# A macaron block on one core: POOL's roots for the routers' first two groups, and another order of work in the QKV stage

### What is the reference?

```python
x = x + 0.5 * ffn(layernorm(x))        # mixture of experts: router, top 2 of 8, 256 -> 1024 -> 256, relu
x = x + attention(layernorm(x))        # 16 heads of 16; local window of 64 and 64 global keys, gated
x = x + 0.5 * ffn(layernorm(x))        # the same experts once more

def attention(h):
    qkv = h @ Wqkv + bqkv
    q, k, v = split(qkv)
    gate = sigmoid(h @ Wg + bg)
    out = (1 - gate) * softmax(q k_near^T / 4) v_near + gate * softmax(q k_glob^T / 4) v_glob
    return out @ Wout + bout

def ffn(h):                            # per expert e: the tokens that chose it, weighted by their probability
    probs = softmax(h @ Wr); top 2
    y[idx] += g * (relu(h[idx] @ W1[e]) @ W2[e])
```

### What was edited?

In both routers POOL takes the root of the first two groups by a power, and VectorE's refining step is left out for these two; the first of them comes before POOL's fills in the first router. ScalarE's roots begin with the third group. In the first router VectorE's split of the weights comes before the shifts. In the second router the output weights come in two DMAs and not in sixteen, and TensorE does 20 idle matmuls (`stir`, whose result nobody reads) ahead of the first projection, not 8. In the QKV stage the first two groups' rows are loaded ahead of the biases on SP's queue, and the weights and the later rows on ScalarE's queue; TensorE transposes the next group between the two pairs of query/key chunks, after 32 idle matmuls at the start, and 4 more at the first turn; ScalarE and VectorE have their work in a new order to match.

```diff
-STIR_FIRST, STIR, STIR_FFN = 12, 8, 32
-STIR_LATER = 3
+STIR_FIRST, STIR, STIR_FFN, STIR_TURN = 12, 8, 32, 4
+STIR_LATER, STIR_WOUT = 3, 20
+STIR_QKV = 32
...
         at_hi, at_lo, projected, x_ready = m.sem("at_hi"), m.sem("at_lo"), m.sem("projected"), m.sem("x_ready")
         wout_in, wout_hi, wout_lo = m.sem("wout_in"), m.sem("wout_hi"), m.sem("wout_lo")
         bias_rows = m.sem("bias_rows")
-        WOUT_LOADS = 2 * PAIRS + 1
+        WOUT_LOADS = 3

     def group(ap, g):
         return ap[g * GTOK:(g + 1) * GTOK, :].rearrange("(p j) d -> p j d", j=GROUP)

     def load_projection(eng, k):
-        for j in range(PAIRS):
-            eng.dma_start(wout32[j * HD:(j + 1) * HD, k, :],
-                          weights["wout"][(2 * j + k) * HD:(2 * j + k + 1) * HD, :]).then_inc(wout_in, 16)
+        rows = weights["wout"].rearrange("(j k r) n -> k j r n", k=KD, r=HD)
+        eng.dma_start(wout32[:, k, :], rows[k]).then_inc(wout_in, 16)

     def steps(ahead, step):
...
             for done in spent:
                 pool.sem_clear(done)

+            def first_root(g):
+                pool.wait_ge(ve_ready, g + 1)
+                pool.tensor_tensor(line[g % ROOT_BUFS][:, :, 0], ve[g % 2][:, :], c["power"][:, :],
+                                   ALU.pow).then_inc(power_ready, 1)
...
                 send(g, 0)
                 send(g, 1)

+            first_root(0)
             if first_time:
...
+                first_root(1)
                 set_mask(link, pool, c)
+            else:
+                first_root(1)
             steps(0, step)
             for b in two:
                 pool.wait_ge(list_out[b], list_base + 16 * 2 * GROUP * (GROUPS // 2))
...
             def roots(g):
                 act.wait_ge(ve_ready, g + 1)
                 act.activation(root[g % 2][:, :], ve[g % 2][:, :], ACT.Ln).then_inc(log_ready, 1)
-                act.wait_ge(log_ready, g + 1)
+                act.wait_ge(log_ready, g - 1)
                 act.activation(root[g % 2][:, :], root[g % 2][:, :], ACT.Exp, scale=-0.5).then_inc(rstd_ready, 1)

...
                     keep(g + 1)
                 if exists(g):
                     exponentials(g)
-                if exists(g + 2):
+                if exists(g) and exists(g + 2):
                     roots(g + 2)
...
                 if g > 0:
                     pe.wait_ge(x_ready, g)
                 if g < 2:
-                    stir(psP[0][:, :], STIR)
+                    stir(psP[0][:, :], STIR_WOUT if g == 0 else STIR)
                 pe.wait_ge(at_lo, g + 1)
                 if g == 0:
...

             def shifts(g):
                 b = g % 2
-                link = Chain(dve, refined, 3 * g)
-                dve.wait_ge(rstd_ready, g + 1)
-                link(dve.tensor_tensor(near[b][:, :], ve[b][:, :], root[b][:, :], ALU.mult))
-                link(dve.scalar_tensor_tensor(near[b][:, :], near[b][:, :], -0.5, root[b][:, :], ALU.mult, ALU.mult))
-                link(dve.scalar_tensor_tensor(line[g % ROOT_BUFS][:, :, 0], near[b][:, :], 1.5, root[b][:, :],
-                                              ALU.add, ALU.mult))
+                if g < 2:
+                    dve.wait_ge(power_ready, g + 1)
+                else:
+                    link = Chain(dve, refined, 3 * (g - 2))
+                    dve.wait_ge(rstd_ready, g - 1)
+                    link(dve.tensor_tensor(near[b][:, :], ve[b][:, :], root[b][:, :], ALU.mult))
+                    link(dve.scalar_tensor_tensor(near[b][:, :], near[b][:, :], -0.5, root[b][:, :],
+                                                  ALU.mult, ALU.mult))
+                    link(dve.scalar_tensor_tensor(line[g % ROOT_BUFS][:, :, 0], near[b][:, :], 1.5, root[b][:, :],
+                                                  ALU.add, ALU.mult))
                 dve.scalar_tensor_tensor(line[g % ROOT_BUFS][:, :, 1], mv[g % 2][:, :, 0], -1.0,
                                          line[g % ROOT_BUFS][:, :, 0], ALU.mult, ALU.mult).then_inc(shift_ready, 1)
...
                     attention_low(g + 3)
                 if exists(g):
                     enter(g)
+                if first_time and exists(g):
+                    weights_low(g)
                 if exists(g + 2):
                     shifts(g + 2)
-                if first_time and exists(g):
-                    weights_low(g)
                 if not first_time and exists(g + 3):
                     add_projection(g + 3)
...
     with nc.Block() as block:
         @block.sync
         def _(sp):
-            sp.dma_start(w32[:, :, 0:3 * D], weights["wqkv"].rearrange("(k p) n -> p k n", p=P)).then_inc(w_in, 16)
-            sp.dma_start(w32[:, :, 3 * D:NG], weights["wg"].rearrange("(k p) n -> p k n", p=P),
-                         allow_slow_non_contiguous=True).then_inc(w_in, 16)
+            sp.dma_start(x[0][:, :, :], group(scratch["acc1"], 0)).then_inc(x_in[0], 16)
             sp.dma_start(bias_qk[:, :], weights["bqkv"][0:2 * D].rearrange("(c p) -> p c", p=P),
                          allow_slow_non_contiguous=True).then_inc(w_in, 16)
             sp.dma_start(bias_v[:, :], weights["bqkv"][2 * D:3 * D].partition_broadcast(P)).then_inc(w_in, 16)
             sp.dma_start(bias_g[:, :], weights["bg"].partition_broadcast(P)).then_inc(w_in, 16)
-
-            def load(i, s):
-                i, b = group_turn(i, s)
-                sp.wait_ge(xn_ready[b], i)
-                sp.dma_start(x[b][:, :, :], group(scratch["acc1"], 2 * i + b)).then_inc(x_in[b], 16)
+            sp.dma_start(x[1][:, :, :], group(scratch["acc1"], 1)).then_inc(x_in[1], 16)

             def store(i, s):
...
                 sp.dma_start(group(scratch["gate"], 2 * i + b), gate[b][:, :, :]).then_inc(gate_out[b], 16)

             def step(i, s):
-                if group_exists(i, s + 3):
-                    load(i, s + 3)
                 if group_exists(i, s):
                     store(i, s)
-            group_steps(sp, 3, step)
+            group_steps(sp, 0, step)
             for b in two:
                 sp.wait_ge(qk_out[b], 64 * turns)
...

         @block.scalar
         def _(act):
+            act.dma_start(w32[:, :, 0:3 * D], weights["wqkv"].rearrange("(k p) n -> p k n", p=P)).then_inc(w_in, 16)
+            act.dma_start(w32[:, :, 3 * D:NG], weights["wg"].rearrange("(k p) n -> p k n", p=P),
+                          allow_slow_non_contiguous=True).then_inc(w_in, 16)
...
                                          scale=rstd[b][:, j:j + 1], bias=shift[b][:, j:j + 1])
                 ins.then_inc(xn_ready[b], 1)

+            def load(i, s):
+                i, b = group_turn(i, s)
+                act.wait_ge(xn_ready[b], i)
+                act.nop(nofuse=True)
+                act.dma_start(x[b][:, :, :], group(scratch["acc1"], 2 * i + b)).then_inc(x_in[b], 16)
+
             def high(i, s):
                 i, b = group_turn(i, s)
...
                     ins = act.activation(xT[b][0][:, k, :], psT[k][:, :], ACT.Copy)
                 ins.then_inc(xT_hi[b], 1)

-            def queries_keys(i, s):
+            def queries_keys(i, s, chunks):
                 i, b = group_turn(i, s)
-                act.wait_ge(qk_out[b], 64 * i)
-                for n in range(4):
+                if 0 in chunks:
+                    act.wait_ge(qk_out[b], 64 * i)
+                for n in chunks:
                     act.wait_ge(qk_sum[n % 2], 4 * i + 2 * b + n // 2 + 1)
                     act.activation(qk[b][:, n, 0, :], psQ[n % 2][:, :], ACT.Identity,
...
                 ins.then_inc(exp_ready[b], 1)

             def step(i, s):
-                if group_exists(i, s):
-                    queries_keys(i, s)
+                if group_exists(i, s + 4) and s > -3:
+                    load(i, s + 4)
                 if group_exists(i, s + 1):
-                    high(i, s + 1)
-                if group_exists(i, s + 2):
-                    normalise(i, s + 2)
+                    queries_keys(i, s + 1, (0, 1))
                 if group_exists(i, s):
                     gates(i, s)
-            group_steps(act, 2, step)
+                if group_exists(i, s + 2):
+                    high(i, s + 2)
+                if group_exists(i, s + 1):
+                    queries_keys(i, s + 1, (2, 3))
+                if group_exists(i, s + 3):
+                    normalise(i, s + 3)
+            group_steps(act, 3, step)

         @block.tensor
         def _(pe):
-            pe.wait_ge(w_lo, 1)
             terms = ((0, 0), (0, 1), (1, 0))
+
+            def stir(times):
+
+                for _ in range(times):
+                    pe.matmul(psQ[0][:, :], c["w1"][:, 0, 0, 0:P], c["w1"][:, 0, 0, 0:GTOK], start=True, stop=True)

             def turn(i, s):
...
                                            c["ident"][:, :])
                 ins.then_inc(turned[b], 1)

-            def queries_keys(i, s):
+            def queries_keys(i, s, chunks):
```

(34 more changed lines are left out.)

### Where does the old version spend its time?

The page is one execution under the profiler, slowest core; times in us unless marked ns, Lnnn a source line. Parts: engine busy times, 40 slices in busy tenths (PEclk is TensorE's granted clock), DMA queues, the critical chain, the costliest instruction groups (busy, mean ns, idle before and its releaser), DMA issues. The chain is left out here.

```text
span 2914.7 us, 86760 instructions
## 1 busy us (share of the span) xinstructions
PE 2530.3 (87%) x26651; PEld 2158.5 (74%) x26652; DVE 1711.4 (59%) x4734; ACT 1606.0 (55%) x3519; POOL 1692.5 (58%) x1906
## 2 busy tenths in 40 slices
PE   5549999999998685888888888868848999999998
PEld 4438888888887353777777777756637888888887
DVE  6763333333333585899999999957843333333333
ACT  6733333333343463888889888857723444434433
POOL 5754444444554343688888888845744555544454
PEclk7659999999999898899999999989969999999999
DMA  8524444444444587344444444425514444444444
GB/s 251 187 85 73 76 76 76 76 76 76 75 75 74 148 209 161 88 96 92 102 93 98 96 94 109 94 72 197 183 49 67 76 76 75 76 76 76 75 76 71
DMA packets 583407, 291.64 MB, mean 100 GB/s; under 512 B 404600, under 2 KB 560890, under 8 KB 583036
## 3 DMA queue, kind: packets, MB, share of 16 engines
q1 hardware_dynamic: 518712, 216.33, 30.7%
q0 software_dynamic: 60992, 73.45, 16.8%
q10 hardware_dynamic: 3588, 0.53, 0.1%
HBM read 162.84 MB, written 98.97 MB: 90 GB/s over the span
## 5 line engine op out<-in xcount | busy, mean ns | idle before, releaser
L1197 DVE SCALAR_TENSOR_TENSOR ffn_hT<-ffn_psH,ffn_hT 128x512 f16<-128x512 f32 x544 | 375.8, 691 | 886.1 <-ACT ffn_hT L1159 886.1
L1105 PE MATMUL ffn_psH<-ffn_xT,const_w 128*128 128x256 f16 x6528 | 740.2, 274 | 10.2 <-DMA ffn_xT<-ffn_parts 10.2
L1119 PE MATMUL ffn_psY<-const_w,ffn_hT 128*128 x6528 | 737.6, 273 | 8.3 <-DVE ffn_hT L1197 8.3
L1105 PEld LDWEIGHTS ffn_psH<-ffn_xT,const_w 128*128 x6528 | 641.0, 98 | 88.0 <-issue 11.2
L1119 PEld LDWEIGHTS ffn_psY<-const_w,ffn_hT 128*128 128x128 f16 x6528 | 639.4, 98 | 84.4 <-issue 9.6
L1168 ACT ACTIVATE ffn_y<-ffn_psY,ffn_entry 128x256 f32<-128x256 f32 x272 | 114.0, 470 | 651.6 <-PE ffn_psY L1119 637.9
L1159 ACT ACTIVATE ffn_hT<-ffn_psH 128x512 f16<-128x512 f32 x544 | 324.3, 597 | 219.7 <-PE ffn_psH L1105 215.3
L1925 ACT ACTIVATE att_prob<-att_psS,att_shift 128x192 f32<-128x192 f32 x1024 | 346.7, 421 | 82.8 <-DVE att_probG L1989 80.9
L1711 POOL TENSOR_TENSOR att_probT<-att_prob,att_probT 128x512 f16<-128x512 f32 x320 | 370.6, 1158 | 25.6
L417 POOL DMA_INDIRECT scratch_list<-route_entry,route_slot_i x256 | 246.7, 963 | 158.7 <-issue 93.8
L1861 PE MATMUL att_psT<-const_ident,att_prob 128*128 128x128 f32 x1536 | 265.6, 287 | 45.8 <-DVE att_probT L1996 41.6
(11 more groups left out here) (199 smaller groups left out, 4115.9 us busy)
## 6 DMA issues: line engine op xcount, KB each, us to landing
att_k<-scratch_ks SPq DMA_DIRECT2D x192, 96.0 KB
route_w<-in_L_ffn_W SPq DMA_DIRECT2D x16, 1024.0 KB, 6.0
att_v<-scratch_vs SPq DMA_DIRECT2D x32, 408.0 KB, 3.3
scratch_vs<-qkv_vrow SPq DMA_DIRECT2D x16, 544.0 KB, 4.7
att_v<-scratch_vs SPq DMA_DIRECT2D x32, 272.0 KB, 3.8
att_v<-scratch_vs SPq DMA_DIRECT2D x64, 136.0 KB, 3.6
route_x<-in_L_attn_hidden_states SPq DMA_DIRECT2D x16, 512.0 KB, 7.6
scratch_acc<-in_L_attn_hidden_states SPq DMA_DIRECT2D x16, 512.0 KB, 9.1
```

What stands on the lines that cost most here:

```text
L1105: ins = pe.matmul(psH[f2][:, f * SLOTS:(f + 1) * SLOTS], w1[:, wh, k * FFN + col:k * FFN + col + P], xT[b][:, xh, k, :], start=(k == 0 and ...
L1119: ins = pe.matmul(psY[b][:, h * D:(h + 1) * D], hT[b][hh][:, f, h * P:(h + 1) * P], w2[:, wh, f * D:(f + 1) * D], start=(f == 0 and (wh, h ...
L1197: dve.scalar_tensor_tensor(hT[b][1][:, 2 * f2:2 * f2 + 2, :].rearrange("p f n -> p (f n)"), psH[f2][:, :], 0.0, hT[b][0][:, 2 * f2:2 * f2 ...
```

### How long did it take before?

| what | value |
|---|---|
| time, median of 3 runs | 2917.14 us (2916.94 to 2918.19) |
| profiled execution | 2916.47 us, span 2914.7 us |
| TensorE busy | 2530.3 us (87%) |
| VectorE busy | 1711.4 us (59%) |
| ScalarE busy | 1606.0 us (55%) |
| POOL busy | 1692.5 us (58%) |
| stretch 950 to 1145 us, about the QKV stage | 195.00 us: PE 146.14, DVE 134.54, ACT 102.58, POOL 84.30; PE clock 0.92; DMA 0.73 |
| stretch 1939 to 2125 us, most of the second router | 186.00 us: PE 154.33, DVE 137.53, ACT 116.84, POOL 103.32; PE clock 0.91; DMA 0.54 |

### What did the forecast say?

The prediction took each of three stages to be limited by a loop across engines: QKV 18, first router 14, second router 8, sum 40 us, cut to 38 for new waits. It forecast 2879 us, range 2867 to 2896.

### Did it help?

Run time went down by 1.3%.

The changed kernel takes 2881.34 us (2879.77 to 2882.4) against 2917.66 us for the kernel before on the same chip: ratio 0.9874, 95% interval 0.9863 to 0.9886, so 36.3 us faster. The profiled execution has a span of 2880.3 us against 2914.7 us.

What follows compares the result with a forecast made beforehand.

Steps and rivals of the forecast that it cites:

- The transposes into TensorE's wait: QKV stage: transposes move into TensorE's 1.30 us wait for a PSUM bank; 0.9 us for 15 groups, 13 us.
- The start of the QKV stage: QKV stage start: row load first, shifts ahead of the low weights and a warm clock give 5 us more.
- The low weights ahead of the shifts in the first router: First router: TensorE's copy waits less for low weights; at most 0.7 us a group, 0.7 x 15 = 10 us.
- POOL's issue of the sends: First router: at most 0.7 us a group can go before POOL's sends are the bound.
- The start of the first router: First router start: 4 us gained without two pairs of table loads.
- The second router: Second router: two large DMAs for output weights, warmer clock and POOL's roots bring the first send forward by 8 us.
- the sends would then run nearly back to back: Second router: after the earlier first send, the sends follow each other nearly without gaps; no size of its own.
- The warm clock there: Second router: the warmer clock is one of three causes of the 8 us earlier first send; no separate size.
- POOL's roots there: Second router: POOL's roots are one of three causes of the 8 us earlier first send; no separate size.
- its two large terms: First router 14 us (10 plus 4) and QKV stage 18 us (13 plus 5).
- 2 us were taken off for new waits: Whole kernel: some of the 40 us sum will be met by new waits, so 38 us.
- The feared loss: QKV stage: VectorE's low parts come late, group grows 10.3 to 13 us, 43 us lost, 2938 us; slower 0.03.

### Why was the prediction right in sum and wrong in the second router?

The forecast was 2879 us, 38 us less; measured were 2881.34 us, 36.3 us less. The main cause of the gain is the QKV stage's shorter group, 10.26 us before and 9.26 us after, 14 us in 14 groups, and it takes two parts of the change at once: the new order of the engines' work, and the loads of the rows on ScalarE's queue and not on SP's.

- **The transposes into TensorE's wait (forecast 13 us).** The size came out at 14.0 us, in part by luck. Ten of the fourteen groups took 8.7 to 9.0 us, about 1.4 us less than before and not the 0.9 us forecast; the other four took 9.4 to 12.6 us, and in each of them ScalarE waited 1.4 to 2.9 us for stores, which the forecast did not have. With the same QKV code in three kernels that ran on one chip there was less of such waiting: the mean group took 8.88 to 9.01 us and the stage 170.2 to 170.6 us, not 175.64. The reason given, that the transposes move into the 1.3 us in which TensorE waited for a PSUM bank, was only half of it. With the old order of TensorE, ScalarE and VectorE put back together and all else as changed, the group took 10.57 us and the stage 195.0 us. With the new order and the rows loaded from SP's queue again, it took 10.24 us, the stage 190.8 us and the kernel 2896.25 us, against 2879.83 us beside it. Neither part shortens the group; both together do. A load that has to wait for the stores of the group before it was issued 8.2 us after its buffer was free (974.40 to 982.57), and VectorE, where the statistics now stand ahead of the second pair of chunks, stood 1.71 us for it. Which of the three engines' orders is needed was not tried by itself. The forecast gave the queue of the loads no part in the period.
- **The start of the QKV stage (forecast 5 us).** The first chunk matmuls came 952.84 - 937.02 = 15.8 us into the stage and 970.91 - 950.91 = 20.0 us before: 4.2 us. The traces show the parts, none of which was run by itself: the rows were there 2.5 us sooner (6.4 us into the stage, before 8.9), the shifts no longer stood behind the low weights, which together brought the first transposes 3.4 us forward, and these took 1.19 and not 1.94 us behind the idle matmuls, at a granted clock of 0.88 and not 0.50.
- **The low weights ahead of the shifts in the first router (forecast 10 us).** Right in mechanism and size. From first send to first gather the router took 182.66 us before and 173.15 us after, 9.5 us less; with this exchange alone undone the router took 10.7 us more than in two kernels on the same chip that left it as changed, and TensorE's wait for the low weights was back at 36.2 us in ten groups. The new bound is POOL's issue of the sends, as forecast.
- **The start of the first router (forecast 4 us).** The first send came at 24.54 and not 28.27 us, 3.7 us sooner; with the roots of two groups back on ScalarE it came at 28.28. What went is ScalarE's Ln, table load and Exp and VectorE's three refining steps. The first group's normalising (`route_xn`) started at 8.08 and not 10.32 us; the second group's, which had two table loads ahead of it, at 15.05 and not 20.34. ScalarE in the kernel before:

```profile
7.69 0.20 ACT L476 ACTIVATE route_root<-route_ve 128x4 f32<-128x4 f32 x1 [5.61 <-DVE route_ve L668]
7.91 1.28 ACT L478 ACT_TABLE_LOAD   x1
9.21 0.21 ACT L478 ACTIVATE route_root<-route_root 128x4 f32<-128x4 f32 x1
10.32 2.08 ACT L462 ACTIVATE route_xn<-route_x,route_line 128x256 f32<-128x256 f32 x4 [0.91 <-DVE route_line L678]
```

The Trainium skill's page "ScalarE: Activation LUTs", section "What ACT_TABLE_LOAD costs", states about 1283 ns for the load, and the trace agrees with 1.28 us; of the further 1380 ns that it adds for a drain the trace shows nothing here, as the load starts 0.02 us after the ACTIVATE before it ends, and the next ACTIVATE starts 0.02 us after the load.
- **The second router (forecast 8 us): wrong.** The stage gave 1.6 us, 221.71 to 220.12, and that is within its spread: four kernels that left it as changed took 219.9 to 221.8 us. The step that failed is that two large DMAs in place of sixteen small ones would bring the output weights sooner. ScalarE got them 11.1 us into the stage, before 10.4. It was not the number of DMAs: in both kernels SP's half stood behind four loads of rows, 0.5 MB each. With that half issued first and nothing else changed, ScalarE started at 6.1 us, the first send came 5.8 us sooner, and the stage took 216.85 us. On the order of work on a queue the Trainium skill's page "DMA: Bandwidth & Descriptors", section "Queues, rings and completion order", says that each DMA engine takes a ring's descriptors in order; that run agrees with it, by the 5.0 us. That the sends would then run nearly back to back had nothing to give: from first send to first gather they took 172.5 us before and 171.7 us after.
- **The warm clock there.** It gave 1.5 us, of which the later weights took 0.7 back: the first group's projection began 15.3 us into the stage and took 5.4 us; before it began at 14.6 us and took 6.9, at a granted clock of 0.50 from 1954.5 to 1961.0 us. That is the 0.8 us by which the first send came sooner. TensorE's idle matmuls ended 4.5 us before the projection; the granted clock was 1.00 (2.4 GHz) during them, 0.50 (1.2 GHz) from 1923.6 to 1925.2 us in the projection, and 1.00 from 1926.7 us on. Nor was it a sure gain: in five other runs with these idle matmuls and the weights 10.4 to 11.3 us into the stage, the projection took 5.4 to 6.9 us. With the weights in time it followed the idle matmuls without a gap, at 1.00 throughout, and took 4.0 us.
- **POOL's roots there.** They helped to bring the first group's normalising forward by 2.7 us (25.5 us into the stage, before 28.2), but its transposes came 6.39 us after the start of the second group's projection in both kernels (32.63 - 26.24 and 31.79 - 25.40): TensorE has them in its queue behind that projection, which waits for other work of VectorE. A root that is ready sooner is of no use there. With the two groups' roots back on ScalarE the first send did come later, 50.1 us into the stage and not 48.5, but there the second group's projection took 5.4 us and not 4.0, at a granted clock of 0.53 and not 1.00; without these 1.5 us it would lie, by estimate, at 48.7 us.

The forecast's sum came out because its two large terms held, 14 + 18 against 13.2 + 18.8, and because 2 us were taken off for new waits, which covered part of the 6.4 us missing in the second router. That is partly luck: the 18.8 us would have been some 24 us with the QKV stage as short as it was in those three kernels. The feared loss, VectorE's low parts behind its other work, did not come: TensorE's chunks waited for VectorE to empty a bank 5 times in the stage, 4.3 us in all, against 15 times and 19.3 us before.

### What carries over to other kernels?

When a reordering takes a wait out of a loop, look at every engine and queue that fed the loop with slack before: a load that stands behind stores on a shared queue can give back all that the new order won, so order and loads have to change together. Before counting issues of DMAs, look at what stands ahead of the wanted ones on the queue, here four loads of 0.5 MB. And an operand made ready sooner pays only if the engine that uses it is not held by work that comes earlier in its program order.

### What was not expected?

The shorter QKV stage runs close to its stores. The mean busy share of the DMA engines in it rose from 0.73 to 0.88 (181 to 200 GB/s over the stage), and ScalarE now waits for the stores of an earlier group:

```profile
ACT qkv_qk L1432 <- DMA scratch_ks<-qkv_qk: 8.3, 5, 2.9
```

One group of the changed kernel, with the 2.9 us wait, took 1075.64 - 1063.01 = 12.6 us. The kernel before shows no such row. Nor was it expected that one code would take 170.2 to 176.2 us in this stage from run to run, more than some of the effects under test. The three short stages were on one chip and the two long ones in other measurements, so chip and run are not told apart. By the totals alone, the low weights put back behind the shifts would seem to cost 5 us and the roots put back on ScalarE to gain 2 us; the spans of the first router show costs of 10.7 and 4.6 us.
